# A new order of steps, three fp32 and two bf16 operand slots, and half of the gathers issued by Pool

## The diff under test

The two rings trade a slot: three fp32 side operand slots and two bf16 slots. The string that weaves the chains is new. The step that loads an image's q and k into its side operands (`qk_load` of layer 0) leaves the chain and becomes `sides`, a step that the string places by a capital letter; the step `shift`, for which no engine had work, is gone. Of every image's gathers SyncE issues the five of the first axis and the pad key, and Pool issues the five of the second axis, with a semaphore of their own. `fc1` becomes two steps with one PSUM tile each. The bias `b_proj0` moves one segment ahead; the two weight segments of layer 0 are loaded behind the first image's gathers and no longer at the start, and those of layer 2 behind the relative rows of the second image in order.

```diff
-ATT_RING, REL_RING, HID_RING = 3, 2, 2
+ATT_RING, REL_RING, HID_RING = 2, 3, 2
...
-    (None, [("rel", 2 * NPOS * 6), ("bv0", C), ("pad_mask", WS + 1)]),
-    (None, [("b_proj0", C), ("w_proj0", 2 * C), ("w_fc1_0", 2 * F)]),
+    (None, [("rel", 2 * NPOS * 6), ("bv0", C), ("pad_mask", WS + 1), ("b_proj0", C)]),
+    (None, [("w_proj0", 2 * C), ("w_fc1_0", 2 * F)]),
...
-    CHAIN += [("rel", 0, 1), ("parts", 0, 1), ("v", 0, 1), ("rel_load", 0, 1), ("qk_load", 0, 1), ("shift", 0, 1),
+    CHAIN += [("rel", 0, 1), ("parts", 0, 1), ("v", 0, 1), ("rel_load", 0, 1),
...
-              ("stats", LN_OF_MLP[_l], 1), ("ln", LN_OF_MLP[_l], 1), ("fc1", _l, 1), ("fc2", _l, 1)]
+              ("stats", LN_OF_MLP[_l], 1), ("ln", LN_OF_MLP[_l], 1), ("fc1", _l, 2), ("fc2", _l, 1)]
...
-    "aaabcabcaacbdabbbdaacababcdaaaaadbacabbabbcbbaaaaaadbbbaabccaaadcbcaacdccabcbbbabcccabbacdbbbadbcccbcddc"
-    "babcddaabbccdcabddcddcabaccdcabcdabcdacbcadadbcddbbccaddbcddadcbddcdacdadcdbbcdabaadccbbabddbaadbbadcaba"
-    "cadadacabbdccacacdacadbbbabbabbccabddadbddbcdccdbdcbcbcdacddccabddcacdddddbddcdcadbdbcdabdcdcdcdcdcbdcbd"
+    "ababaacdcdabAabcdaaabcbdabBacaadaaacabbdaaaaaabbbbbdababaacabaaCcabbabbbbcDaaccdbbbabcccbadbbccabddbcdbb"
+    "dacccccbcddadbbacccccadbcacddacdcdaccabcdbccadbcddcdddbbddaaddbcaaddcbdbccaddcaaacbbacdadbababbaaaadabbd"
+    "bacdadabccbbbdccbccadcabdcbbbadbdaccbccbcbcabbcacabcdddccbdbcddcadbcdcdadddddddaddbcdadbdcdcdbcddcdcdcda"
+    "dbcd"
...
+        def gather(eng, u, axis, landed):
+
+            pitch = NPOS * NH
+            for tile_, p, token, row0, rows_, cols in REL_PIECES:
+                src = rel_scratch[u, token, (axis * NM + (row0 if axis == 0 else 0)) * NH:]
+                step_r = pitch * cols + (NH if axis == 0 else 0)
+                step_c = pitch + (NH if axis == 1 else 0)
+                src = bass.AP(src.tensor, src.offset, [[step_r, rows_], [step_c, cols], [1, WS * NH]])
+                eng.dma_start(rel[u][p:p + rows_ * cols, tile_, axis * WS * NH:(axis + 1) * WS * NH], src)\
+                   .then_inc(landed[u], 16)
+            if axis == 0:
+                eng.dma_start(pad_key[u], rel_scratch[u, WN:N, 2 * NM * NH:]).then_inc(landed[u], 16)
...
-            for n in L0_SEGMENTS:
-                load(n)
...
+                    gather(sp, u, 0, rel_loaded)
...
-                if (stage, k, u) == ("qk_load", 0, 1):
+                if (stage, NTH.get((stage, k, u))) == ("rel_load", 0):
+                    for segment in L0_SEGMENTS:
+                        load(segment)
+                if (stage, NTH.get((stage, k, u))) == ("rel_rows", 1):
                     for segment in L2_SEGMENTS:
                         load(segment)
...
-                if (stage, k) == ("qk_load", 0):
+                if stage == "sides":
 
                     nth = OPERANDS.index(u)
                     sp.wait_ge(*read(USES["qk", 0, u, 0][0]))
...
                 if stage == "rel_rows":
-                    pe.wait_ge(rel_loaded[u], 16 * (2 * len(REL_PIECES) + 1))
+                    pe.wait_ge(rel_loaded[u], 16 * (len(REL_PIECES) + 1))
+                    pe.wait_ge(rel_loaded_w[u], 16 * len(REL_PIECES))
...
             for stage, k, u, n in ORDER:
+                if stage == "rel_load":
+                    pool.wait_ge(rel_written[u], 16)
+                    gather(pool, u, 1, rel_loaded_w)
                 if stage == "stats":
```

More of the change, by code:

```diff
@@ L109 @@
     ("rel", [("w_proj1", 2 * C), ("bv1", C)]),
-    ("b_proj0", [("dft", NT * 2 * MODES), ("fw1", FP * P), ("idft", 3 * N)]),
+    ("w_proj0", [("dft", NT * 2 * MODES), ("fw1", FP * P), ("idft", 3 * N)]),
 ]
@@ L162, in order @@
     chains = [iter([(stage, k, u, n) for stage, k, steps in CHAIN for n in range(steps)]) for u in range(B)]
-    return [next(chains["abcd".index(image)]) for image in INTERLEAVE]
+    return [next(chains["abcd".index(image)]) if image in "abcd" else ("sides", 0, "ABCD".index(image), 0) for image in INTERLEAVE]
 ORDER = order()
@@ L173 @@
 ATTENTIONS = [_u for _s, _k, _u, _n in ORDER if (_s, _k) == ("parts", 1)]
-OPERANDS = [_u for _s, _k, _u, _n in ORDER if (_s, _k) == ("qk_load", 0)]
+OPERANDS = [_u for _s, _k, _u, _n in ORDER if _s == "sides"]
 GROUPS = [(_k, _u, ATTN_STEPS[_k][_n][1]) for _s, _k, _u, _n in ORDER if _s == "attn" and ATTN_STEPS[_k][_n][::2] == ("S", 0)]
@@ L189, in psum_uses @@
         kinds = {"ln": "s", "qk": "b", "v": "b", "rel": "bb", "rel_rows": "b", "top": "b", "top_rows": "s",
-                 "mix": "s", "proj": "b", "fc1": "bb", "fc2": "b", "hid": "s", "adapt": "b", "dft": "b",
+                 "mix": "s", "proj": "b", "fc1": "b", "fc2": "b", "hid": "s", "adapt": "b", "dft": "b",
                  "mix1": "b", "mix2": "b", "idft": "b"}.get(stage, "")
@@ L204 @@
 LAST_STEP = {step[0]: step for step in ORDER}
-TOPS = [_u for _s, _k, _u, _n in ORDER if (_s, _k) == ("top_rows", 1)]
+TOPS = [_u for _s, _k, _u, _n in ORDER if (_s, _k, _n) == ("top", 1, TOP_STEPS[1] - 1)]
 LAST_L0 = [_u for _s, _k, _u, _n in ORDER if (_s, _k) == ("fc1", 0)][-1]
@@ L354, in program @@
         rel_loaded = [sem(f"rel_loaded{u}") for u in range(B)]
+        rel_loaded_w = [sem(f"rel_loaded_w{u}") for u in range(B)]
         rel_step = sem("rel_step")
@@ L556, in _ @@
                 if (stage, k, u) == ("stats", LN_L1, LAST_L0):
-                    for count in all_filled([USES["fc1", 0, u2, 0][1] for u2 in range(B)]):
+                    for count in all_filled([USES["fc1", 0, u2, 1][0] for u2 in range(B)]):
                         sp.wait_ge(*count)
@@ L767, in _ @@
                     have(pe, f"w_fc1_{k}")
[L768 to L772, removed]
+                    for count in inputs(uses[0], *USES["ln", LN_OF_MLP[k], u, 0]):
+                        pe.wait_ge(*count)
+                    for m in range(4 * n, min(4 * n + 4, FM)):
                         for kt in range(2):
-                            last = mm(tile(use)[:, m % 4 * N:(m % 4 + 1) * N], w_fc1_all[k][:, kt, m * P:(m + 1) * P],
+                            last = mm(tile(uses[0])[:, m % 4 * N:(m % 4 + 1) * N], w_fc1_all[k][:, kt, m * P:(m + 1) * P],
                                       xt_all[u][:, kt, :], start=kt == 0, stop=kt == 1)
-                        if m % 4 == 3 or m == FM - 1:
-                            last.then_inc(full[use[0]], 1)
+                    last.then_inc(full[uses[0][0]], 1)
                 if stage == "fc2":
                     have(pe, f"w_fc2_{k}")
-                    for count in inputs(uses[0], *USES["fc1", k, u, 0]):
+                    for count in inputs(uses[0], *USES["fc1", k, u, 0], *USES["fc1", k, u, 1]):
                         pe.wait_ge(*count)
@@ L795, in _ @@
                 if stage == "adapt":
-                    pe.wait_ge(hid_step, (NTH[stage, k, u] + 1) * 3)
+                    pe.wait_ge(hid_step, (NTH["hid", 0, u] + 1) * 3)
                     for count in inputs(uses[0]):
@@ L837, in _ @@
                 if stage == "idft":
-                    pe.wait_ge(z_step, (NTH[stage, k, u] + 1) * 3)
+                    pe.wait_ge(z_step, (NTH["mix2", 0, u] + 1) * 3)
                     for count in inputs(uses[0]):
@@ L938, in _ @@
                     have(act, "b_fc1")
[L939 to L943, removed]
+                    act.wait_ge(*filled(uses[0]))
+                    for m in range(4 * n, min(4 * n + 4, FM)):
+                        last = nc.scalar.activation(ft[u][:, m, :], tile(uses[0])[:, m % 4 * N:(m % 4 + 1) * N], ACT.Gelu,
                                                     bias=b_fc1[:, k, m:m + 1])
-                        if m % 4 == 3 or m == FM - 1:
-                            last.then_inc(taken[use[0]], 1)
+                    last.then_inc(taken[uses[0][0]], 1)
                 if stage == "hid":
@@ L1043, in _ @@
                     dve.wait_ge(setup_zero, 1)
-                    dve.wait_ge(rel_loaded[u], 16 * (2 * len(REL_PIECES) + 1))
+                    dve.wait_ge(rel_loaded[u], 16 * (len(REL_PIECES) + 1))
+                    dve.wait_ge(rel_loaded_w[u], 16 * len(REL_PIECES))
                     terms = rel[u][0:SMALL, 2, :].rearrange("p (a r h) -> p a r h", a=2, h=NH)
@@ L1201, in _ @@
                     gp.memset(v[u][:, :, :, HD], 1.0).then_inc(setup_v[u], 1)
-                if stage in ("parts", "fc1"):
+                if stage in ("parts", "fc1") and n == 0:
                     norm, bias = (LN_OF_ATTN, "b_proj") if stage == "parts" else (LN_OF_MLP, "b_fc2_")
```

## The program it belongs to

```python
# x: (4, 16, 16, 192), fp32
# layer 0: attention in windows of 14x14 (padded), 12 heads of 16, relative terms, then an MLP
y = layer_norm(x, eps=1e-6)
q, k, v = split(windows(pad(y)) @ w_qkv + b_qkv)
logits = (q * 0.25) @ k.T + rel_h[..., None] + rel_w[:, :, :, None, :]   # rel_h = q . rel_pos_h, rel_w = q . rel_pos_w
x = x + unwindows(softmax(logits) @ v @ w_proj + b_proj)
x = x + gelu(layer_norm(x) @ w_fc1 + b_fc1) @ w_fc2 + b_fc2
# layer 1: adapter, 192 -> 12 -> 192
hid = layer_norm(x) @ W1 + b1
x = x + (hid * sigmoid(1.702 * hid)) @ W2 + b2
# layer 2: attention over all 256 tokens, 12 heads, then an MLP
x = x + attention(layer_norm(x))
x = x + gelu(layer_norm(x) @ lin1_w + lin1_b) @ lin2_w + lin2_b
# layer 3: rfft2, two block-diagonal complex layers with relu and softshrink, irfft2
x = x + irfft2(softshrink(block_mlp(rfft2(x))))
```

## Where the time went without the edit

| what | value |
|---|---|
| time, median of 3 | 370.94 us (370.55 to 371.76) |
| profiled execution | 367.06 us, span 365.2 us |
| granted TensorE clock, mean | 0.902 |
| TensorE busy | 319.5 us (87%) |
| VectorE busy | 177.6 us (49%) |
| ScalarE busy | 140.4 us (38%) |
| Pool busy | 39.7 us (11%) |

### One profiled run, no edit

One profiled execution on the slowest core, in us unless ns is written; L12 is line 12 of the kernel. 1 busy time (PEld: TensorE's weight loads), 2 busy tenths in 40 slices (PEclk: granted clock), 3 DMA queues, 4 the chain that ended last, 5 costly groups with the idle time before them and its releaser, 6 DMA issues. The chain is left out here.

```text
span 365.2 us, 6348 instructions
## 1 busy us (share of the span) xinstructions
PE 319.5 (87%) x2460; PEld 251.9 (69%) x2460; DVE 177.6 (49%) x439; ACT 140.4 (38%) x255; POOL 39.7 (11%) x87
## 2 busy tenths in 40 slices
PE   1877695799789989899998979798889999999996
PEld 1665574776467768778877757545566877988986
DVE  3522256423434544573664797748954731530125
ACT  3353311042203165326665325165275556244030
POOL 1252000000000210200301031001020000120000
PEclk9999969555855699999999999959999999999999
DMA  8944449200111011000071037810171000000002
GB/s 248 244 153 126 145 136 324 56 2 23 50 49 34 5 42 38 3 2 3 6 206 49 3 99 217 262 47 2 28 205 31 3 1 3 2 23 0 0 2 66
DMA packets 19575, 26.85 MB, mean 74 GB/s; under 512 B 2821, under 2 KB 15889, under 8 KB 19162
## 3 DMA queue, kind: packets, MB, share of 16 engines
q1 hardware_dynamic: 17978, 23.61, 23.3%
q10 hardware_dynamic: 1568, 2.84, 2.1%
HBM read 15.14 MB, written 8.21 MB: 64 GB/s over the span
## 5 line engine op out<-in xcount | busy, mean ns | idle before, releaser
L1083 DVE TENSOR_REDUCE top<-big 98x4 f32<-98x784 f32 (+1 forms) x48 | 51.5, 1094 | 55.5 <-PE big L595 43.3
L920 ACT ACTIVATE probs<-big 98x784 f32<-98x784 f32 (+1 forms) x48 | 43.1, 923 | 55.9 <-PE big L581 44.9
L774 PE MATMUL big<-area,par 128*128 128x256 f32 x192 | 43.0, 381 | 0.6 <-DVE top L1083 0.6
L774 PEld LDWEIGHTS big<-area,par 128*128 128x128 f32 x192 | 35.9, 190 | 7.0 <-issue 2.4
L595 PE MATMUL big<-k_side,q_side 47*98 47x196 f32 x192 | 28.7, 463 | 13.4 <-DMA q_side<-rel_turned 13.4
L595 PEld LDWEIGHTS big<-k_side,q_side 47*98 47x98 f32 x192 | 23.2, 234 | 16.7 <-issue 15.6
L1151 DVE TENSOR_TENSOR x<-big,x 128x384 f32<-128x384 f32 x20 | 11.1, 555 | 44.7 <-PE big L784 33.4
L784 PE MATMUL big<-par,area 128*128 128x192 f32 x192 | 32.8, 327 | 0.1
L1194 POOL TENSOR_TENSOR var<-mv,eps 128x2 f32<-128x2 f32 x20 | 4.1, 205 | 258.8 <-DVE mv L996 258.8
L784 PEld LDWEIGHTS big<-par,area 128*128 128x128 f32 x192 | 31.2, 189 | 0.8 <-issue 0.6
L581 PE MATMUL big<-q_side,k_side 48*98 48x196 f32 x192 | 27.2, 419 | 0.6 <-DMA q_side<-area 0.6
(11 more groups left out here) (119 smaller groups left out, 445.1 us busy)
## 6 DMA issues: line engine op xcount, KB each, us to landing
rel_scratch<-area ACTq DMA_DIRECT2D x4, 660.0 KB, 5.2
qs<-q_parts SPq DMA_DIRECT2D x4, 576.0 KB, 4.8
ks<-k_main SPq DMA_DIRECT2D x4, 384.0 KB, 5.7
par<-packed SPq DMA_DIRECT2D x1, 1440.0 KB, 5.8
q_side<-rel_turned SPq DMA_DIRECT2D x16, 84.0 KB
par<-packed SPq DMA_DIRECT2D x1, 1154.0 KB, 9.4
q_parts<-qk_part SPq DMA_DIRECT2D x4, 288.0 KB, 2.8
par<-packed SPq DMA_DIRECT2D x1, 1056.0 KB, 11.3
```

Source lines behind the costliest of these rows:

```text
L774: last = mm(tile(use)[:, m % 4 * N:(m % 4 + 1) * N], w_fc1_all[k][:, kt, m * P:(m + 1) * P], xt_all[u][:, kt, :], start=kt == 0, stop=kt == 1)
L920: nc.scalar.activation(probs[nth % 2][0:rows, kt, :, 0:cols], tile(uses[0])[0:rows, :].rearrange("p (j n) -> p j n", j=GH)[:, :, 0:cols], ...
L1083: vec.tensor_reduce(into, src, AX.X, ALU.max, negate=True).then_inc(taken[uses[0][0]], 1)
```

## A guess before measuring

TensorE was taken to set the end, busy 319.5 of 365.2 us. From 370.9 us, 8 for the wait and 2 for the clock came off and 3 for slots and Pool's issues went on: 364 us, between 354 and 374.

## On the chip

The kernel now needs 9.5% less time.

The changed kernel takes 335.35 us (median of 4, 334.42 to 338.15) against 370.75 us; the ratio is 0.9055, 95% interval 0.8997 to 0.9112. The forecast was 364 us, 354 to 374. Executions of one kernel differ in when the clock falls; where a spread matters, single times are given with their clocks.

What follows compares the result with a forecast made beforehand.

Steps and rivals of the forecast that it cites:

- TensorE is neither full nor fast in the first attention: First attention, 40 to 120 us: 13.4 us of 80 idle, at a granted clock of 0.83, 0.57, 0.66 and 0.51.
- The wait for the turned rows falls from 13.4 us, 8 of it removed: First attention's maxima: their wait for relative terms, blamed on SyncE's issue behind ten gathers, loses 8 of 13.4 us.
- Denser work keeps the clock up, I take 2 us: First attention, mean clock 0.64 over 80 us: each 0.02 of clock worth about 2 us; 2 us taken as gain.
- 3 us given back for two bf16 slots and Pool's issues: Third image's bf16 operands wait for first image's logits, Pool's five gathers precede its layer norm part: 3 us lost.
- Half of the gathers on Pool cuts SyncE's issue to 4 us for an image: SyncE's gather issue ahead of the relative terms' load: from 8.11 us to about 4 us for an image.
- The strongest way to the other side: Waits only move: Pool's slow gathers and second attention's two slots cost 3 us each, no clock gain; about 375; slower 0.20.

## Looking back

### Why the prediction was right about the direction and wrong about the size and the cause

**The main cause.** The new order of steps made the kernel faster, by some 32 of the 35 us; the gathers on Pool and the traded slots did not. With everything of the change but the new order and the rings, the kernel took 368.2 us (ratio 0.997, no difference from the kernel before). With the new order but two fp32 and three bf16 slots it took 336.4 us, and with the new order but all gathers on SyncE 338.3 us, against 335.35 us for the whole change. The order acts in two ways of like size: in the profiled executions TensorE idles 14.1 us less, 45.7 us before and 31.6 after, and its unchanged 2460 matmuls take 14.8 us less, as its clock is at half (1.2 GHz) for 38 us in place of 72.

**"TensorE is neither full nor fast in the first attention" was right.** Most of both halves of the gain lies there: between 40 and 120 us of the kernel before the clock was 0.83, 0.57, 0.66 and 0.51 with 13.4 us idle.

**"The wait for the turned rows falls from 13.4 us, 8 of it removed" was right in kind and small.** It fell to 2.0 us, 11.4 less. But the reason given was wrong: that the load of these rows is late because SyncE issues it behind an image's gathers. In the kernel before, ScalarE has copied the rows of the three images out at 39.29, 60.40 and 96.93 us, and SyncE issues them at 39.31, 60.43 and 96.96. With Pool's gathers in the old order the wait was 14.0 us. The wait is the round trip of one image's rows: TensorE turns them, ScalarE copies them, SyncE issues four DMAs, and the matmuls that look for the maxima read what has landed. From the first of the four issues to those matmuls it took 5.16, 5.47 and 5.22 us. Before, the second image's transposes end at 59.5 us and its maxima start at 65.9, with 0.48 us of matmuls in between. The new order puts the fourth image's v (its value projection, matmuls of 128 rows) and the first image's logits there, and the wait is 0.86 us. With the maxima of two images put back near their rows, in the otherwise new kernel, the wait was 10.5 us and the kernel took 347.3 us: 12 us more, with 12.3 us more idle time.

**"Denser work keeps the clock up, I take 2 us" was the step that failed.** The mechanism was named and the term mis-sized sevenfold: TensorE's busy time fell by 14.8 us. The kernel before was treated as if its clock could rise by hundredths, while the records show two levels and whole stretches at the lower one: 30 us from 63 to 93, 23 us from 101 to 124. Here 34 us less at half gave 14.8 us, 0.43 us for each. That the clock alone can give this was shown in the old order: with idle matmuls (their results are overwritten) put into the three waits, the kernel's own matmuls took 302.8 us in place of 319.5, and the four times, 346.2 to 365.0 us, went with the clock, 0.99 to 0.934. The terms in full: the wait for the rows gave 11.4 us where 8 were forecast, the clock 14.8 where 2 were, and the bf16 wait gave 2.2 where 3 were to be lost; that is 28.4 of the 28.9 us between the profiled spans.

**What the prediction did not see: a stretch at half has a beginning and an end, and the order sets both.** In the first attention the clock fell in, or at most 1.5 us behind, a wait of 1.6 to 6.0 us (before: at 46, 63 and 101 us; after: only at 65). It came back behind the start of a group of matmuls that use all 128 rows, 1.3 to 4.8 us behind it at every return in the first attention, in all the kernels profiled: before, behind the fourth image's v, which starts at 90.30 us. TensorE in the kernel before, in its timeline (start us, us, what, idle before):

```profile
65.90 5.55 PE L595 MATMUL big<-k_side,q_side 47*98 47x196 f32 x32 [5.97 <-DMA q_side<-rel_turned]
...
90.30 3.91 PE L660 MATMUL big<-par,area 128*98 128x192 f32 x12
94.14 1.90 PE L679 MATMUL big<-par,area 98*112 98x98 f32 x9
```

and its busy time by stretch around it:

```profile
66.00:90.00 24.00, 24.00 (x194) 18.50 (x198) 9.74 (x20) 6.13 (x10) 0.00 (x0) 0.50 0.08 19
...
90.00:94.00 4.00, 4.00 (x24) 2.90 (x16) 0.43 (x1) 0.00 (x0) 0.00 (x0) 0.55 0.29 83
94.00:97.00 3.00, 3.00 (x21) 2.06 (x19) 2.62 (x10) 0.87 (x2) 0.00 (x0) 1.00 0.02 5
```

From 66 to 90 us TensorE is busy without a gap on small matmuls, at 0.50; in the window that starts at 94 it is at 1.00. Removing the waits alone was not enough: an old order with more work between rows and maxima had no wait for the rows left and took 365.6 us, with the clock at half from 66 to 116 us, because that v had been moved away. With v moved back among the small matmuls the kernel took 346.8 us in four of six executions, at a clock of 0.96, and 363.5 and 363.8 us in two, at 0.90. With eight idle 128-row matmuls added there instead it took 347.95 us (346.66 to 349.67). More work and 17.6 us less time, with the kernel's own matmuls down by 19.2 us (321.0 to 301.8), leaves no other cause than the clock. The rest of the way to 335.35 us is idle time, 40.5 against 31.6 us, and the added work. Not every fall has a wait at it: with the maxima of two images put back near their rows, the clock fell a second time at 85 us, when TensorE had been busy 8.79 of the 9 us before on small matmuls.

The Trainium skill, "TensorE: Matmul & The Clock Gate", section "HAM oscillation — how this bites in real kernels", tells of DMA waits ahead of each burst of matmuls that bring the clock down again every time. By that rule the waits are the thing to remove, and the falls in this trace agree: at 46, 63 and 101 us, with waits of 3.23, 5.97 and 4.17 us. The fall at 85 us that was just told does not. For the way back the same page, section "What's actually happening", goes by how busy TensorE has lately been. By the busy time of the records this case differs: 47.45 of 48 us busy at 0.50, from 66 to 114 us of the order without a wait for the rows, and the measurement decides.

**"3 us given back for two bf16 slots and Pool's issues" did not come.** The wait for bf16 operands was 0.9 us with two slots and 3.1 with three, and the slots changed no time. The strongest way to the other side, waits that only move, did not come true in the change, but it did when only the distance between rows and maxima was widened in the old order: the waits for the rows went, others came, and the idle time fell by only 3.5 us. (Its two waits of 3 us would have added up to 377 us, not to about 375.)

**"Half of the gathers on Pool cuts SyncE's issue to 4 us for an image" was right** (3.86 us for five against 8.11 for ten) and worth some 3 us: with all gathers on SyncE the kernel took 338.3 us, where 1 to 7 us over the whole change fit the intervals. There TensorE idled 38.7 us in place of 31.6, and a better clock, 0.969 against 0.944, hid most of it. The Trainium skill, "DMA: Bandwidth & Descriptors", section "Issuing engines are not separate DMA queues", says that issuing from several engines saves the sequencer's issue time and no more. The trace agrees as to the issue time, 4.25 us less on SyncE for an image.

**Open.** What of the 128-row matmuls goes with the return of the clock was not told apart. The added matmuls differ from the small ones in rows and in columns (128x128 against 47x98). The fourth image's v, behind which the clock came back too, has the same 98 columns and 192 against 196 streamed through, so those two shapes differ in rows and not in columns; but one record of it takes 194 ns at full clock (2.33 us for 12) and one of the small ones 93 (2.24 us for 24), so rows and time per matmul still go together. It was not shown why the clock falls a second time in some executions and not in others, with the same kernel. And the new order was never run with the weight loads in their old places, so a share of theirs in the new order is not excluded; in the old order they changed no time.

### What to carry to other kernels

Where the page shows a stretch at half clock, look for two things: the wait in front of it, and the first long group of matmuls behind it that uses all 128 rows. Both can be moved by the order alone, and here a group of 4 us moved to the right place took a kernel from 365.6 to 346.8 us in four of six executions. Price such a stretch from its length (0.43 us for each us at half between these two kernels, 0.38 with the waits filled, 16.7 us for 44 us less at half, and 0.50 with the eight matmuls added, 19.2 us for 38) and not as a small rise of the mean. When a change comes with a new order, price the order first: count the work that stands between a DMA's source and its user for every image. Before a late load is put down to the issues ahead of it, compare the time at which its source was ready with the time at which it was issued.

### What was not expected of the hardware

- TensorE was busy for 47.45 of 48 us and its clock stayed at 0.50; the records' busy share alone did not tell whether the clock comes back.
- Matmuls whose results are overwritten made a kernel faster: 5.63 us of added matmuls took it from 365.6 to 347.95 us, and the same 24 matmuls of 47 rows took 4.24 us ahead of them and 2.24 behind.
- One kernel can have times in clusters that go with its clock: 346.1 to 346.9 us at 0.96, and 363.5 and 363.8 us at 0.90.
